# Loading the down-projection weights two chunks at a time

## The diff under test

A load now fills two neighbouring slots with two hidden chunks (512 KB), and is recorded as a writer of both. The prefetch is called after every second hidden chunk instead of after each, and the list of loads is a list of pairs. The matmuls, their order and the size of the ring stay as they were, and the pairs that are still in the ring at a turn are not loaded again.

```diff
-    def load_wd(hc, slot):
-        pl.op("sp", dma("sp", wdr[:, slot, :], wd_scr[hc]),
-              reads=[r_scr_d[hc]], writes=[r_wdr[slot]], dma="d_wd%d" % slot)
+    def load_wd2(hc0, sp):
+        pl.op("sp", dma("sp", wdr[:, sp * 2:sp * 2 + 2, :],
+                        wd_scr[hc0:hc0 + 2].rearrange("a p d -> p a d")),
+              reads=[r_scr_d[hc0], r_scr_d[hc0 + 1]],
+              writes=[r_wdr[sp * 2], r_wdr[sp * 2 + 1]],
+              dma="d_wd%d" % sp)
...
         if not first:
-            load_wd(0, 0)
+            load_wd2(0, 0)
...
             if not first:
-                if i < 3:
-                    load_wd(i + 1, i + 1)
-            elif 8 <= i < 12:
-                load_wd(i - 8, i - 8)
+                if i == 0:
+                    load_wd2(2, 1)
+            elif i in (8, 10):
+                load_wd2(i - 8, (i - 8) // 2)
...
-        wd_order = [(g2, hc) for g2 in range(3) for hc in hc_orders[g2]]
-        widx = [4]
+        pairs = []
+        for g2 in range(3):
+            rng = range(0, H3C, 2) if g2 != 1 else range(H3C - 2, -1, -2)
+            pairs.extend((g2, p) for p in rng)
+        widx = [2]
 
         def wd_prefetch():
-            if widx[0] < len(wd_order):
-                g2, hc2 = wd_order[widx[0]]
+            if widx[0] < len(pairs):
+                g2, p0 = pairs[widx[0]]
                 widx[0] += 1
-                resident = (g2 == 1 and hc2 >= H3C - 4) or \
-                           (g2 == 2 and hc2 < 4)
+                resident = (g2 == 1 and p0 >= H3C - 4) or \
+                           (g2 == 2 and p0 < 4)
                 if not resident:
-                    load_wd(hc2, hc2 % 4)
+                    load_wd2(p0, (p0 // 2) % 2)
...
-                wd_prefetch()
+                if idx % 2 == 1:
+                    wd_prefetch()
                 if fin_q:
                     fin_q.pop(0)()
```

## The program it belongs to

```python
# attention: y = ((q k^T / 8) * causal) v, 16 heads of 64, L = 2048, D = 1024
x = _layernorm(x + _L0_attn_ref(x, Wqkv_w, Wqkv_b, out_w, out_b), axis=-1)
# feed-forward: HIDDEN = 3072, weights int * 1/127
gate = jnp.einsum('bsd,hd->bsh', x, wg)
up = jnp.einsum('bsd,hd->bsh', x, wu)
h = jax.nn.silu(gate) * up
ffn = jnp.einsum('bsh,dh->bsd', h, wd)
x = _layernorm(x + ffn, axis=-1)
```

## Baseline

| | before |
|---|---|
| median time of 2 runs | 2191.52 us (2185.08 to 2197.96) |
| profiled execution | 2198.25 us |
| its span on the slowest core (core 4) | 2196.7 us |
| span of the 8 cores | 2153.7 to 2196.7 us |
| TensorE matmul busy | 1822.4 us (83%) |
| VectorE, ScalarE, GpSimd busy | 407.3, 403.3, 285.4 us |
| mean granted TensorE clock, core 4 | 0.894 of full speed |
| share of the span in the chain that ended last | PE 69%, DMA 13% |

### Profiler output for the unedited kernel

The page is one execution under the profiler, slowest core; times in us unless marked ns, Lnnn a source line. Parts: engine busy times, 40 slices in busy tenths (PEclk is TensorE's granted clock), DMA queues, the critical chain, the costliest instruction groups (busy, mean ns, idle before and its releaser), DMA issues.

```text
span 2196.7 us, 26398 instructions; the slowest of 8 cores (2153.7 to 2196.7 us)
## 1 busy us (share of the span) xinstructions
PE 1822.4 (83%) x9392; PEld 861.7 (39%) x9556; DVE 407.3 (19%) x803; ACT 403.3 (18%) x679; POOL 285.4 (13%) x263
## 2 busy tenths in 40 slices
PE   0777879998788788999868787999978878899986
PEld 0343444443244344444324344444323434444432
DVE  0212121121121212111121212211112121212111
ACT  0131221110013122111002213111101312211101
POOL 2032242100003021000002203000000312100001
PEclk9977889999987788999989787999988768799998
DMA  9128099965610002223541100322452010022265
GB/s 173 19 19 116 1 118 144 165 111 164 181 39 11 29 1 72 82 77 91 168 125 39 39 1 20 96 77 77 125 180 79 5 40 1 15 87 77 71 178 163
DMA packets 127936, 180.01 MB, mean 82 GB/s; under 512 B 58800, under 2 KB 58816, under 8 KB 127424
## 3 DMA queue, kind: packets, MB, share of 16 engines
q1 hardware_dynamic: 73728, 151.03, 23.4%
q0 software_dynamic: 54080, 27.28, 11.5%
HBM read 188.76 MB, written 35.65 MB: 102 GB/s over the span
## 4 chain that ended last, share of the span: by engine, by line
PE 69%; DMA 13%; issue 5%; DVE 5%; POOL 3%; ACT 3%; SPq 0%; DVEq 0%; POOLq 0%; ACTq 0%
PE pF L741 13%; PE pF L733 13%; PE pF L411 11%; PE pF L821 10%; PE pF L593 7%; PE pF L470 5%; DMA wdr<-wd_scr 5%; DMA wu_scr<-wuT 5%; PE pF L386 2%; DMA wo_bf<-woT 2%; PE pF L513 2%; ACT v_tm L478 2%; PE pF L536 1%; DVE h1f L639 1%; PE pF L552 1%
## 5 line engine op out<-in xcount | busy, mean ns | idle before, releaser
L821 PE MATMUL pF<-wdr,h_fm 128*128 128x512 bf16 x1444 | 348.9, 395 | 59.6 <-DMA wdr<-wd_scr 57.4
L733 PE MATMUL pF<-x_fm,wgr 128*128 128x512 bf16 x1508 | 362.4, 381 | 13.4 <-DMA wgr<-wg_scr 8.2
L741 PE MATMUL pF<-x_fm,wur 128*128 128x512 bf16 x1500 | 359.6, 379 | 4.0 <-DMA wur<-wu_scr 2.1
L411 PE MATMUL pF<-x_fm,wqkv_bf 128*128 128x512 bf16 x1000 | 239.7, 403 | 16.8 <-DVE x_fm L396 9.9
L821 PEld LDWEIGHTS pF<-wdr,h_fm 128*128 128x128 bf16 x1472 | 143.1, 100 | 264.2 <-issue 117.9
L755 DVE TENSOR_TENSOR h_fm<-silu_s,pF 128x512 bf16<-128x512 bf16 x192 | 132.1, 688 | 534.7 <-PE pF L741 534.7
L733 PEld LDWEIGHTS pF<-x_fm,wgr 128*128 128x128 bf16 x1536 | 150.2, 98 | 194.2 <-issue 17.2
L741 PEld LDWEIGHTS pF<-x_fm,wur 128*128 128x128 bf16 x1536 | 150.2, 98 | 183.9 <-issue 3.5
L752 ACT ACTIVATE silu_s<-pF 128x512 bf16<-128x512 f32 x192 | 114.7, 597 | 552.1 <-PE pF L733 552.1
L593 PE MATMUL pF<-wo_bf,y_fm 128*128 128x512 bf16 x480 | 170.8, 534 | 9.5 <-issue 9.5
L692 ACT ACTIVATE sqs<-h1f 128x1024 bf16<-128x1024 f32 x64 | 67.3, 1051 | 562.8 <-DVE h1f L840 391.3
(11 more groups left out here) (80 smaller groups left out, 1031.4 us busy)
## 6 DMA issues: line engine op xcount, KB each, us to landing
wdr<-wd_scr SPq DMA_DIRECT2D x256, 256.0 KB, 3.1
wgr<-wg_scr SPq DMA_DIRECT2D x96, 256.0 KB, 2.7
wur<-wu_scr SPq DMA_DIRECT2D x96, 256.0 KB, 2.7
x_tm<-x SPq DMA_DIRECT2D x32, 512.0 KB, 4.5
out<-out_sb SPq DMA_DIRECT2D x32, 512.0 KB, 3.4
wqkv_bf<-wqkvT POOLq DMA_DIRECT2D x8, 768.0 KB, 24.2
wg_scr<-wgT POOLq DMA_DIRECT2D x24, 256.0 KB, 12.1
wu_scr<-wuT POOLq DMA_DIRECT2D x24, 256.0 KB, 12.5
```

Of the source, the lines that this page charges most:

```text
L411: last = e.matmul(pF[:, b, :], wqkv_bf[:, kc, oc * P:(oc + 1) * P], x_fm[:, kc, :], start=(kc == 0), stop=(kc == DC - 1))
L733: last = e.matmul(pF[:, b, :], wgr[:, slot, kc, :], x1_fm[:, kc, t2 * 512:(t2 + 1) * 512], start=(kc == 0), stop=(kc == DC - 1))
L741: last = e.matmul(pF[:, b, :], wur[:, slot, kc, :], x1_fm[:, kc, t2 * 512:(t2 + 1) * 512], start=(kc == 0), stop=(kc == DC - 1))
L821: last = e.matmul(pF[:, 1 + 2 * j + n2, :], h_fm[:, hc, gc * P:(gc + 1) * P], wdr[:, slot, n2 * 512:(n2 + 1) * 512], start=False, stop=(id ...
```

## On the chip

Change in run time: +4.0%.

| | before | changed |
|---|---|---|
| ratio to before | 1 | 1.0401 (95% interval 1.0357 to 1.0446) |
| range of the executions | 2185.08 to 2199.57 us | 2269.07 to 2296.34 us |
| core 4: span of the profiled execution | 2196.7 us | 2273.9 us |
| core 4: wait of the matmuls for `wdr` | 57.4 us, 50 times | 129.1 us, 95 times |
| cores 4 to 7: the same wait, mean | 53.3 us | 129.9 us |

The change makes the kernel 4.0% slower, 0.0401 x 2191.5 = 88 us.

A forecast was written before the change was run, and what follows sets the result against it. It took late weight loads, stalling TensorE's down projection matmuls, as the bound. Shortfalls of 128 us, less 57 of old waits, plus 10 for collisions and 5 for clock, gave +86, rounded down to +80: 2272 us, range 2205 to 2335.

The forecast's parts named there:

- The main cause: Down projection: a pair's load gets two steps of lead instead of three, 2.67 us, or 1.78 us in the last group.
- I take 4.5 us: Weight ring of the down projection: a 512 KB load was taken to land in 4.5 us, as x_tm's loads did.
- the 128 us forecast for the shortfalls: Down projection: five shortfalls of 1.83 us per group of three, of 2.72 us in the last; 32 us a sweep, four sweeps.
- the old waits drop out, except for perhaps 10 us: Down projection: the 57.4 us of waits for wdr vanish, except about 10 us of collisions with x and output transfers.
- moves no other work: Load issues: the change halves their number, which the SP queue did not limit, and leaves other work in place; no time added.
- The 5 us for the clock: Down projection matmuls: idle gaps lower the granted clock; only 5 us added, as the gaps are shorter than an earlier 4.43 us wait.
- The rival, that 512 KB lands in 3.4 us and all is well: Weight loads: landing like the stores, shortfalls are 15 us a sweep, as the old waits, about 2195 us; within 2%: chance 0.26.

## Review

### Why the prediction was right

The kernel became slower by 4.01% (interval 3.57% to 4.46%), about 88 us; forecast were 80 us more, 2272 us in a range of 2205 to 2335 us.

**The main cause, as forecast: with four slots, a load of two chunks has two steps of matmuls to cover it, and needs longer than that.** (A step is the matmuls on one hidden chunk: 1.33 us in the groups of three token chunks, 0.89 us in the last group.) On core 4 the matmuls of the down projection waited 129.1 us for the weights instead of 57.4 us, and ran 10.0 us longer; the span grew by 77.2 us. The chain that ended last shows the cycle: 2.77 us of matmuls on a pair, then 3.56 to 3.67 us until the load into its slots has landed, again and again. In the first groups of the four sweeps, where nothing else is in the way, the waits rose from 1.6 to 25.0 us. When the ring was made six slots deep, so that the same 512 KB loads had four steps, those first groups waited 0.2 us, all waits fell to 52.8 us and the time to 2186 to 2195 us, as before the change.

**Both halves of it count.** When a pair was fetched by two loads of 256 KB that both waited for the later slot, the ratio was 1.0187 and the wait 87.3 us: waiting for the second slot is a little under half of the loss (28% to 65% by the interval). The other part comes from the single completion of 512 KB: of two loads the first chunk is there after 2.7 us, about the two steps of 2.67 us that cover it, while the one load brings both after 3.7 us. The prediction added up both in one sum and was right to.

**The step "I take 4.5 us" for the landing of 512 KB was too high.** It was taken from the loads of x. The pairs landed in 3.7 us. Of the 128 us forecast for the shortfalls of landing against lead, 4 x (1.83 + 2.72) = 18 us belong to the first reloads at the eight turns to a new group of token chunks, and 110 us to the middle of the groups. There core 4 measured 129.1 - 42.4 = 86.7 us, the 42.4 us being the first waits at the eight turns.

**The step "the old waits drop out, except for perhaps 10 us" was wrong too, in the other direction.** The old waits were mostly not a steady shortfall: 42.8 of their 57.4 us on core 4 came within 18 us after a turn, where three stores of 512 KB and the first reloads meet. These did not drop out: the same stretches of the changed kernel hold 50.6 us. Its first waits at the eight turns (3.05 to 7.38 us each) add up to the 42.4 us, where 18 + 10 = 28 us were forecast, and the one reload at a turn looked at above took 6.24 us to land. That the change "moves no other work" did not hold there: the first reload of a group, which stood ahead of all stores in the queue of DMA issues, now stood behind the first one, and was issued 5.4 to 7.0 us after the group's first matmul instead of 1.8 to 3.4 us. So the mechanism was right, but that the sum came so close, +80 us against +88 us, is in part luck: one term was 23 us too large and another 14 us too small.

**That this was only the order of the SP queue, a pair's reload standing behind a store that is not ready, fell.** With the stores moved behind later steps, the changed kernel still took 1.0338 of before, with 120.0 us of waits; in the last group four waits of 2.1 to 2.4 us took the place of one long one. The kernel before gained from the same move as well (about 22 us, 57.4 to 41.9 us of waits on core 4).

**The 5 us for the clock were about right, though the busy time grew by 10.0 us.** Waits of about 1.3 us cost no clock (24 matmuls in 5.34 us, 0.22 us each); after the 6.62 us wait 23 matmuls took 7.57 us, 0.33 us each. On core 4, 113 matmuls have a record of over 0.5 us (0.38 us is the usual one), against 96 before. These follow each other every 0.43 us instead of 0.222 us, so the 17 more cost about 3.5 us. The rest is no clock: the last matmul before a wait has no successor to overlap with, so that 12 matmuls take 2.75 us where 24 on end take 5.34 us, 0.16 us more for each wait. In the first group of the last sweep, at a granted clock of 1.00 in both kernels, TensorE was busy 29.95 us before and 31.65 us after the change. The 45 more waits come to about 7 us, a term that the prediction did not have.

**The rival, that 512 KB lands in 3.4 us and all is well, was nearer on the landing than on the time.** The landing was 3.7 us, but even the late release alone, with 256 KB loads that landed in 2.9 us, cost 1.87%.

The Trainium skill, page "DMA: Bandwidth & Descriptors", section "Rules for kernel authors", asks for 1 MiB or more in each DMA for bandwidth, and for the load to be issued early and waited on late so that the fixed cost is hidden. The landings agree with the first, since twice the bytes took 3.7 us instead of 3.1 us. But the time here followed the second: the ring has 1 MiB in all, and larger loads out of the same ring are loads issued later.

**What stays open.** With six slots, pairs still took about 30 us more than singles. Nearly all of the difference in waits stands at the turns: within 18 us after them core 4 waited 46.7 us with pairs and 27.7 us with singles, 19.0 of the 19.8 us between the two. The first reload of a pair came later there (5.4 to 6.7 us after the group's first matmul, against 1.8 to 3.4 us) and took longer to land (4.0 to 6.4 us, against 2.5 to 2.8 us). Which of the two costs how much was not taken apart.

### What to carry to other kernels

In a ring of fixed size, count the lead of a load in steps of work: from the release of the last slot that it waits for to the first use of anything that it brings. Merging loads shortens that lead and delays the completion at once. A lead above the landing takes the waits out of the steady part, but in these runs merging did not pay even then: in the ring of six, with 5.3 us of lead for 4.0 us of landing, pairs were about 30 us behind singles. The halved number of DMA issues showed as a gain in none of them. When a sum rests on a median landing, size the landings at the collisions (here stores at a group's turn) by themselves.

### What the hardware showed that was not expected

The landing time hardly grew with the size: 256 KB in 3.1 us and 512 KB in 3.7 us, with x's loads of 512 KB at 4.1 to 4.5 us and the stores at 3.4 to 3.5 us. The same 256 KB load took 2.9 us (median) with two issued together into a ring of four and 3.6 us as a single in the ring of six, so one median does not carry over to another kernel. The first reload at a turn, with stores in flight, took 6.24 us; moving the stores four steps on took 26.7 us off the first waits at the turns, but only 9.1 us off all waits, as the stores (5.0 us) and the loads around them were slower instead. Waits of about 1.3 us, again after every 5.3 us of matmuls, left the matmuls at 0.22 us each; after one of 6.62 us the next 23 took 0.33 us each. Each wait also cost about 0.16 us of matmul time by itself, at a granted clock of 1.00.
